# Routed expert products from split parts, in a decoder of several layers on one core

### Which function is being tuned?

```python
x = x + L0_attn(layernorm(x), ...)
x = x + L0_xattn(ctx_512, layernorm(x), ...)
x = x + L0_ffn(layernorm(x), ...)          # the part that changes
x = x + L1_attn(layernorm(x), ...)         # 16 heads, projections of x
x = x + L1_xattn(ctx_512, layernorm(x), ...)
x = x + L1_ffn(layernorm(x), ...)

def _L0_ffn_ref(hidden_states, router_w, gate_up_proj, down_proj, shared_gate_w, shared_up_w, shared_down_w):
    E, H, I = (8, 256, 512)
    ...
    top_vals, top_idx = jax.lax.top_k(logits, TOP_K)      # TOP_K = 1
    ...
    xr = x[None, :, :] * scores.T[:, :, None]
    gate_up = jnp.einsum('eth,ehf->etf', xr, gate_up_proj)
    gate, up = jnp.split(gate_up, 2, axis=-1)
    routed = jnp.einsum('etf,efh->eth', up * jax.nn.silu(gate), down_proj)
    routed_sum = routed.sum(axis=0)
    shared = jax.nn.silu(x @ shared_gate_w) * (x @ shared_up_w) @ shared_down_w
    return (shared + routed_sum).reshape(orig_shape)
```

### What was edited?

For tiles 1 to 14 the gate and up product is made by `product3`: the tile's expert weights are rounded by ScalarE and their remainder taken by VectorE, two tiles ahead, into two pairs of buffers on space that the shared weights and the shared rows held; the turned rows are split in the same way. Tile 0 stays in plain float32. Each tile's rows are loaded one tile sooner. The last shared piece goes ahead of the tiles, the filler products there fall from 16 to 4, and 12 filler products stand behind the shared down product. Some semaphores of small loads are merged, which is left out here.

```diff
+        even_high, even_low = (sb(n, [P, K, 2 * FI], F32R) for n in ("even_high", "even_low"))
+        assert cursor[0] <= at_c
+        cursor[0] = at_xh
+        odd_high, odd_low = (sb(n, [P, K, 2 * FI], F32R) for n in ("odd_high", "odd_low"))
+        expert_high, expert_low = (even_high, odd_high), (even_low, odd_low)
+        cursor[0] = at_xn
+        rows_high, rows_low = (sb(n, [P, 2, K, P], F32R) for n in ("rows_high", "rows_low"))
...
-        BEFORE = 3
+        BEFORE = 4
         WARM = 10
         FILL = 6
-        WAIT_FILL = 16
+        GATHER_FILL = 12
+        WAIT_FILL = 4
...
             sp.wait_ge(scattered, 16 * T)
-            for j in range(3):
+            for j in range(4):
                 load_tile(j)
             for j in range(NSLOT):
-                if j + 3 < NSLOT:
-                    load_tile(j + 3)
+                if j + 4 < NSLOT:
+                    load_tile(j + 4)
...
+            def rows_remainder(j):
+                dve.wait_ge(xgT_out, j + 1)
+                dve.tensor_tensor(rows_low[:, j % 2].rearrange("p k r -> p (k r)"), ps[0][:, 0:E],
+                                  rows_high[:, j % 2].rearrange("p k r -> p (k r)").bitcast(F32), ALU.subtract)\
+                    .then_inc(rows_low_out, 1)
+
+            def expert_remainder(j, k, e):
+                dve.wait_ge(expert_high_ready, K * (j - 1) + k + 1)
+                dve.tensor_tensor(expert_low[j % 2][:, k:k + 1, :], gu[:, ds(e, 1), k, :],
+                                  expert_high[j % 2][:, k:k + 1, :].bitcast(F32), ALU.subtract).then_inc(expert_low_ready, 1)
+
+            def tile_of(j):
+                return dve.value_load(tile_expert[0:1, j:j + 1], min_val=0, max_val=NEXP - 1)
+
+            dve.wait_ge(tile_ready, 1)
+            e = tile_of(1)
+            for k in range(K):
+                expert_remainder(1, k, e)
             for j in range(NSLOT + 2):
                 if j < NSLOT:
                     routed_hidden(j)
+                if j + 1 < NSLOT:
+                    rows_remainder(j + 1)
+                if j + 2 < NSLOT:
+                    e = tile_of(j + 2)
+                    expert_remainder(j + 2, 0, e)
                 if j >= 2:
                     routed_out(j - 2)
-            for i in range(FB + BEFORE, 2 * FB):
-                shared_hidden(i)
+                if j + 2 < NSLOT:
+                    expert_remainder(j + 2, 1, e)
...
+                rows = rows_high if j else xgT
+                act.activation(rows[:, j % 2].rearrange("p k r -> p (k r)"), ps[0][:, 0:E], ACT.Copy).then_inc(xgT_out, 1)
...
+            def expert_rounded(j, k, e):
+                act.activation(expert_high[j % 2][:, k:k + 1, :], gu[:, ds(e, 1), k, :], ACT.Copy).then_inc(expert_high_ready, 1)
+
+            def tile_of(j):
+                return act.value_load(tile_expert[0:1, j:j + 1], min_val=0, max_val=NEXP - 1)
+
+            act.wait_ge(tile_ready, 1)
+            act.wait_ge(gu_in, 16 * NEXP)
+            act.wait_ge(sgu_ready, 2 * FB)
+            e = tile_of(1)
+            for k in range(K):
+                expert_rounded(1, k, e)
             turned_rows(0)
             for j in range(NSLOT + 1):
                 if j < NSLOT:
                     routed_gate(j)
                 if j + 1 < NSLOT:
                     turned_rows(j + 1)
+                if j + 2 < NSLOT:
+                    e = tile_of(j + 2)
+                    expert_rounded(j + 2, 0, e)
                 if j >= 1:
                     turned_hidden(j - 1)
-            for i in range(FB + BEFORE, 2 * FB):
-                shared_gate(i)
+                if j + 2 < NSLOT:
+                    expert_rounded(j + 2, 1, e)
...
+                wait_past(pe, rows_low_out, j - 1)
...
-                for bank in range(2):
-                    for k in range(K):
-                        last = pe.matmul(ps[1 + 4 * (j % 2) + bank][:], xgT[:, j % 2, k, :], gu[:, ds(e, 1), k, bank * FI:(bank + 1) * FI],
-                                         start=(k == 0), stop=(k == K - 1))
+                if j == 0:
+                    for bank in range(2):
+                        for k in range(K):
+                            last = pe.matmul(ps[1 + bank][:], xgT[:, 0, k, :], gu[:, ds(e, 1), k, bank * FI:(bank + 1) * FI],
+                                             start=(k == 0), stop=(k == K - 1))
+                else:
+                    pe.wait_ge(rows_low_out, j)
+                    for bank in range(2):
+                        bc = slice(bank * FI, (bank + 1) * FI)
+                        for k in range(K):
+                            pe.wait_ge(expert_low_ready, K * (j - 1) + k + 1)
+                            last = product3(ps[1 + 4 * (j % 2) + bank][:], rows_high[:, j % 2, k, :], rows_low[:, j % 2, k, :],
+                                            expert_high[j % 2][:, k, bc], expert_low[j % 2][:, k, bc], k == 0, k == K - 1)
                 last.then_inc(gu_done, 1)
                 return e
 
             def turn_hidden(j):
                 pe.wait_ge(rh_ready, j + 1)
                 wait_past(pe, rhT_out, j - 1)
+                if j == 0:
+                    pe.wait_ge(sh_ready, 2 * FB)
...
-            pe.wait_ge(sh_ready, FB + BEFORE)
+            pe.wait_ge(sh_ready, 2 * FB - 1)
...
-                    if b == 1:
-                        pe.wait_ge(sgate_ready, 2 * FB)
...
-            shared_up(2 * FB - 1, (0,))
-            pe.wait_ge(y_out, NSLOT - 1)
-            shared_up(2 * FB - 1, (1,))
-            shared_down_parts(0, FB - 1)
-            pe.wait_ge(sh_ready, 2 * FB)
-            shared_down_parts(FB - 1, FB)
+            shared_down_parts(0, FB)
+            for i in range(GATHER_FILL):
+                pe.matmul(ps[0][:, 0:P], ones[:], ident[:], start=True, stop=True)
             pe.wait_ge(y_out, NSLOT)
             transpose_norm(2 * B, 0)
```

More of the change, by code:

```diff
@@ L158, in decoder @@
         shared_raw = sb("shared_raw", [P, 2, K, FI])
+        cursor[0] = at_s
+        even_high, even_low = (sb(n, [P, K, 2 * FI], F32R) for n in ("even_high", "even_low"))
[5 more added lines that the diff above has]
+        rows_high, rows_low = (sb(n, [P, 2, K, P], F32R) for n in ("rows_high", "rows_low"))
         cursor[0] = at_c
@@ L295, in decoder @@
         ln3_step = sem("ln3_step")
-        rw_in, sd_in, dn_in, zeroed = sem("rw_in"), sem("sd_in"), sem("dn_in"), sem("zeroed")
+        vectors_in, sd_in, dn_in, zeroed = sem("vectors_in"), sem("sd_in"), sem("dn_in"), sem("zeroed")
         lgT_out = sem("lgT_out")
@@ L310, in decoder @@
         yg_added = sem("yg_added")
+        expert_high_ready, expert_low_ready, rows_low_out = sem("expert_high_ready"), sem("expert_low_ready"), sem("rows_low_out")
         head_in = [sem(f"head_in{i}") for i in range(2)]
-        slopes_in, nw_in, wo_in, late_in, fb_in = sem("slopes_in"), sem("nw_in"), sem("wo_in"), sem("late_in"), sem("fb_in")
+        wo_in, late_in, fb_in = sem("wo_in"), sem("late_in"), sem("fb_in")
         whi_ready, vhi_ready, v_split = sem("whi_ready"), sem("vhi_ready"), sem("v_split")
@@ L326, in decoder @@
         wo_used = sem("wo_used")
-        fg_in, facol_in = sem("fg_in"), sem("facol_in")
+        rows_in = sem("rows_in")
         ln45_step = sem("ln45_step")
@@ L424, in _ @@
             sp.dma_start(gam[:, 0:1], a["gamma"].broadcast_to([P, 1])).then_inc(small_in, 16)
-            sp.dma_start(rw[:], a["rw"]).then_inc(rw_in, 16)
-            sp.dma_start(slopes[:], a["slopes"].broadcast_to([P, H1])).then_inc(slopes_in, 16)
-            sp.dma_start(nw[:], a["nw"]).then_inc(nw_in, 16)
+            sp.dma_start(rw[:], a["rw"]).then_inc(vectors_in, 16)
+            sp.dma_start(slopes[:], a["slopes"].broadcast_to([P, H1])).then_inc(vectors_in, 16)
+            sp.dma_start(nw[:], a["nw"]).then_inc(vectors_in, 16)
             for e in range(NEXP - LATE):
@@ L493, in _ @@
                 sp.dma_start(fa[:, i], a["fa"][i].rearrange("(k p) n -> p k n", p=P)).then_inc(fa_in[i], 16)
-            sp.dma_start(fgrow[:], a["fg"].rearrange("(o r) n -> o r n", o=1).broadcast_to([P, 2, E])).then_inc(fg_in, 16)
-            sp.dma_start(facol[:], a["facol"]).then_inc(facol_in, 16)
-            sp.dma_start(fbrow[:], a["fbrow"].rearrange("(o r) n -> o r n", o=1).broadcast_to([P, 2, E])).then_inc(facol_in, 16)
+            sp.dma_start(fgrow[:], a["fg"].rearrange("(o r) n -> o r n", o=1).broadcast_to([P, 2, E])).then_inc(rows_in, 16)
+            sp.dma_start(facol[:], a["facol"]).then_inc(rows_in, 16)
+            sp.dma_start(fbrow[:], a["fbrow"].rearrange("(o r) n -> o r n", o=1).broadcast_to([P, 2, E])).then_inc(rows_in, 16)
             ov = out.rearrange("b (t p) e -> (b t) p e", p=P)
@@ L541, in _ @@
                 pool.tensor_tensor(awl[:, w], aw[:, w], awh[:, w].bitcast(F32), ALU.subtract).then_inc(aw_split, 1)
-            pool.wait_ge(rw_in, 16)
+            pool.wait_ge(vectors_in, 48)
             step(pool.tensor_copy(rwh[:], rw[:]))
```

(13 more changed lines are left out.)

### What does the profiler show before the change?

The page is one execution under the profiler, slowest core; times in us unless marked ns, Lnnn a source line. Parts: engine busy times, 40 slices in busy tenths (PEclk is TensorE's granted clock), DMA queues, the critical chain, the costliest instruction groups (busy, mean ns, idle before and its releaser), DMA issues.

```text
span 675.0 us, 10965 instructions
## 1 busy us (share of the span) xinstructions
PE 642.4 (95%) x3850; PEld 528.8 (78%) x3850; DVE 313.5 (46%) x955; ACT 291.2 (43%) x638; POOL 243.3 (36%) x261
## 2 busy tenths in 40 slices
PE   8978889898989999999999999999999999999997
PEld 5956667676755666788888888888888988799997
DVE  5989988875411111182312121222121212288998
ACT  6478878875312222174332323333333333630452
POOL 7137774531400000054584444444444312241220
PEclk9989999999999999999999999999999999999999
DMA  8350000004931111125202101010100004100001
GB/s 284 125 180 2 2 1 2 1 1 181 370 135 32 47 47 41 39 64 188 64 1 62 40 23 39 23 39 23 39 23 0 0 0 132 41 0 2 0 2 62
DMA packets 25049, 39.80 MB, mean 59 GB/s; under 512 B 3184, under 2 KB 17712, under 8 KB 24880
## 3 DMA queue, kind: packets, MB, share of 16 engines
q1 hardware_dynamic: 24240, 37.17, 16.4%
q0 software_dynamic: 768, 2.10, 1.0%
HBM read 33.23 MB, written 6.03 MB: 58 GB/s over the span
## 4 chain that ended last, share of the span: by engine, by line
PE 69%; DVE 18%; ACT 7%; issue 4%; POOL 2%; DVEq 0%; POOLq 0%; ACTq 0%
PE banks L1469 10%; PE banks L1471 10%; PE banks L1470 10%; PE banks L1699 8%; PE banks L1823 4%; PE banks L1812 4%; PE banks L1715 4%; PE banks L1912 2%; PE banks L1813 2%; PE banks L1824 2%; PE banks L1567 2%; DVE work L756 2%; ACT pr L1265 2%; DVE top L753 1%; PE banks L1560 1%
## 5 line engine op out<-in xcount | busy, mean ns | idle before, releaser
L992 DVE TENSOR_TENSOR masked<-banks,decay 128x512 f32<-128x512 f32 x32 | 22.1, 691 | 143.5 <-PE banks L1813 143.5
L659 POOL TENSOR_TENSOR square_sum<-square_sum,squares 128x512 f32<-128x512 f32 x32 | 41.1, 1285 | 126.2 <-ACT squares L1372 126.2
L1469 PE MATMUL banks<-xh,wh 128*128 128x512 f32 (+1 forms) x200 | 80.3, 401 | 0.2 <-DVE xl L740 0.2
L1471 PE MATMUL banks<-xh,wl 128*128 128x512 f32 (+1 forms) x200 | 77.2, 386 | 0.0
L1470 PE MATMUL banks<-xl,wh 128*128 128x512 f32 (+1 forms) x200 | 77.1, 386 | 0.0
L1699 PE MATMUL banks<-gu,xgT 128*128 x120 | 54.2, 594 | 1.8 <-ACT xgT L1301 1.8
L589 POOL TENSOR_TENSOR qm<-qT,headmask 128x256 f32<-128x256 f32 x64 | 38.6, 617 | 36.3 <-PE banks L1560 34.3
L1001 DVE SCALAR_TENSOR_TENSOR heads<-gd,banks 128x512 f32 (+1 forms) x32 | 22.0, 687 | 62.8 <-PE banks L1824 62.8
L1372 ACT ACTIVATE squares<-banks 128x512 f32<-128x512 f32 x32 | 19.2, 599 | 64.4 <-DVE heads L1001 64.4
L1567 PE MATMUL banks<-ident,pr 128*128 128x128 f32 x192 | 33.0, 282 | 12.3 <-ACT prT L1272 11.6
L1471 PEld LDWEIGHTS banks<-xh,wl 128*128 128x128 f32 x200 | 37.6, 188 | 8.4
(11 more groups left out here) (289 smaller groups left out, 1788.3 us busy)
## 6 DMA issues: line engine op xcount, KB each, us to landing
gu<-in_gu SPq DMA_DIRECT2D x8, 1024.0 KB, 8.7
head_raw<-in_heads SPq DMA_DIRECT2D x16, 384.0 KB, 3.0
dn<-in_dn SPq DMA_DIRECT2D x8, 512.0 KB, 10.6
v_raw<-in_vpairs SPq DMA_DIRECT2D x8, 256.0 KB, 2.6
wo<-in_wo SPq DMA_DIRECT2D x1, 2048.0 KB, 9.5
sorted_in<-zero_row SPq DMA_DIRECT2D x15, 128.0 KB, 3.6
xg<-sorted_in SPq DMA_DIRECT2D x15, 128.0 KB, 2.2
sorted_out<-yb SPq DMA_DIRECT2D x15, 128.0 KB, 1.7
```

The lines of the kernel that those rows point to most:

```text
L659: pool.tensor_tensor(square_sum[:, half], square_sum[:, half], squares[:, half], ALU.add)\
L992: dve.tensor_tensor(masked[:, p, :, 0:S], banks[:, 4:6, 0:S], decay[:, ds(h, 1), :].broadcast_to([P, TB, S]), ALU.mult)
L1469: pe.matmul(dst, lh, rh, start=first, stop=False)
L1471: return pe.matmul(dst, ll, rh, start=False, stop=last)
```

### How long did it take before?

| | us |
|---|---|
| time, median of 3 (678.32 to 678.43) | 678.38 |
| profiled execution: its time, its span | 676.71, 675.0 |
| TensorE busy in the span | 642.4 (95%) |
| VectorE, ScalarE busy in the span | 313.5 (46%), 291.2 (43%) |
| first gate and up product to last down product | 194.16 to 284.05 |
| in 210 to 280 us: TensorE, VectorE, ScalarE busy | 70.00, 13.49, 16.14 of 70 |

### What was predicted before the run?

TensorE was taken to set the pace in the tile loop: 14 times 0.63 us is 8.8 us, less some 1.2 us for the rows' remainder, 7.6 us; with some register-load loss, 671.2 us, range 668.8 to 675.5.

### Faster or slower?

Change in run time: -0.93%.

The changed kernel takes 672.12 us (median of 20 runs, 670.56 to 679.01), the kernel before in the same rounds 678.61 us (677.51 to 685.28): the ratio is 0.9907, with a 95% interval of 0.9885 to 0.9928, or 4.9 to 7.8 us less. 672.12 us lies inside the range given, 0.9 us above the forecast. The profiled execution takes 672.17 us, with a span of 670.3 us.

What follows compares the result with a forecast made beforehand.

Steps and rivals of the forecast that it cites:

- Period from 5.82 to 5.19 us per tile: Tile loop on TensorE: twelve split matmuls at 0.23 us take 2.80 us instead of 3.43 us, so the period falls to 5.19 us.
- The parts fit beside the product: Tile loop: making the parts leaves ScalarE about 3.7 us and VectorE about 4.1 us per tile, both within 5.19 us.
- Register loads as the danger: Tile loop: expert-number loads stall VectorE and ScalarE 2 us per tile, VectorE reaches 6.1 us, kernel about 682 us; slower 0.10.
- Nothing lost ahead of the tiles: Ahead of tiles: last shared piece (2.8 us) replaces 12 of 16 fillers, tile 1's rounding ends in time; nothing counted.
- The rows' remainder costs some 1.2 us: First two tiles, without a down product to hide VectorE's remainder, start about 1 us later each; some 1.2 us subtracted.
- Behind the tiles nothing comes back: Behind the tiles: 2.8 us leave TensorE, but the end waits for the gathers, so they give nothing back.
- the forecast 0.63 us: Tile loop: gain per tile from the split gate and up product, counted 14 times for 8.8 us.

### Why was the prediction right, and which steps were not?

The main cause of the measured gain is the gate and up product of 14 tiles, made of three float32r matmuls in place of one plain float32 matmul. It takes 2.75 us per tile instead of 3.43 us, on the engine that has no gap in the loop. With plain products put back and everything else of the change kept, the kernel took 677.34 us, and 672.17 us with the split ones on the same chip: the split is worth about 5.2 us, most of the 6.5 us that the change gained (678.61 to 672.12 us). It is worth this only with the sooner loads of the rows, as the last step below shows.

- *Period from 5.82 to 5.19 us per tile.* Right. The price came from the shared pieces, which use the same kind of matmul, and was slightly high: the twelve take 2.75 us, not 2.80, and the period is 5.13 us. A plain float32 matmul of 512 columns takes 3.43 / 4 = 0.86 us here, a float32r one 0.23 us, a ratio of 3.7. The Trainium skill, "FP8 and Floating Point Precision", section "TensorE Precision Notes", says that true FP32 takes 4 passes through the array; by that alone three passes would take 3/4 of 3.43, an estimate of 2.57 us. The trace bears out the direction, and the measured 2.75 us decides.
- *The parts fit beside the product.* Right. A rounding of 1,024 columns takes 1.05 us (estimated 1.04) and a remainder 1.22 us (estimated 1.25). In the period from 215.75 to 220.88 us VectorE is busy 3.72 us and ScalarE 3.35 us of 5.13 us (4.1 and 3.7 us were forecast), while TensorE has no gap.
- *Register loads as the danger.* The strongest way to the other side was a stall of 2 us per tile for the expert's number. It does not occur. The load takes a median of 0.28 us in ScalarE's queue and 0.30 us in VectorE's, with two short instructions behind it 0.45 and 0.52 us, beside the engines' own work: from 210 to 270 us ScalarE waits 0.3 us in all for issue, and VectorE not at all.
- *Nothing lost ahead of the tiles.* Wrong. The step compared when the first turned rows would be copied, and tile 0's product does start as forecast, 12.14 us after the sixth shared piece, where it was 11.98 us. But the step did not ask what TensorE does meanwhile. With plain products it was 11.23 us, so some 0.9 us that the rest of the change had gained there were given up: ScalarE rounds tile 1's weights before it copies tile 0's rows, and TensorE worked only 0.56 of 2.50 us; in the profiled execution the granted clock then fell to 0.50, and tile 0's product took 5.39 us instead of 3.70 us. With 12 filler products instead of 4 ahead of tile 0 its product took 3.69 us and the kernel 669.95 us; with the rounding behind the copy, 3.69 us and 669.73 us. Another execution of the changed kernel worked 0.45 of the same 2.50 us, kept its clock there and lost 1.2 us to a fall behind the gathers. So this is a loss of some executions, and what decides between them stays open. The two levels seen, 0.50 and 1.00, are the 1.2 and 2.4 GHz that the Trainium skill's "TensorE: Matmul & The Clock Gate", section "What's actually happening", gives as the clock's two states. The windows of this kernel agree: they show 0.50 and 1.00, and values between them only where the level changes inside a window.
- *The rows' remainder costs some 1.2 us.* Too small. The waits of TensorE ahead of tiles 1 and 2 grew from 0.83 and 0.40 us to 1.72 and 1.33 us, 1.8 us together. Each of the two starts was rightly put about 1 us later, which is 2 us, but the sum took only 1.2 us. From tile 3 on the down product hides it, as forecast.
- *Behind the tiles nothing comes back.* Right. From the last down product to the turned rows of the next norm it is 11.16 us, 10.90 us before: the gathers set it (the addition of the gathered rows waits 4.75 us for them), and the 2.8 us taken from TensorE there bring nothing.
- *The sooner loads.* The prediction gave them no term and saw no condition in them. They are one: with each tile's rows loaded as late as before, the changed kernel takes 687.88 us, more than the kernel before. The copy of a result now stands on VectorE behind weight remainders, so its store goes out later, and the load issued behind that store closes a ring of 6.46 us per tile, more than the 5.82 us that the split was to shorten.

That the sum came out so near is in part luck, since two misses of opposite sign met. From tile 3 to the last down product the loop gained 8.4 us, where twelve times the forecast 0.63 us is 7.6 us. The first three tiles, which by the forecast gain and lose about the same, lost 1.9 us in the profiled execution, the clock's fall among it.

### What carries over to other kernels?

Where TensorE has no gap and the other engines are idle, a plain float32 product is worth splitting into three float32r ones, if the parts can be made ahead. Price it from a split product that the kernel already has. When the helpers get new work, follow their order of work around the loop, since a small copy or load that stood behind nothing now stands behind that work; give the transfer one more tile of lead. Ahead of the loop, ask not only when the first product starts but what TensorE does until then, and put work for the second tile behind what the first one needs.

### What did the runs show of the hardware?

The same idle pattern of TensorE (gaps of 0.68 to 0.81 and 1.25 to 1.38 us around 0.44 us of work) was followed by a granted clock of 0.50 in one execution of the changed kernel and by 1.00 in another, with tile 0's product at 5.39 and 3.69 us; gaps of 0.56 to 0.61 us around as much work were followed by 1.00 in both profiles that have them. Falls of the clock stand in seven of the eight profiles of this case, the kernel before's among them, in different places; their cost went from nothing that shows (44 to 52 us) to 1.7 us (tile 0's product). And an expert's number loaded into a register on ScalarE and VectorE in each tile, 0.28 and 0.30 us in their queues, showed no cost in the loop beyond 0.3 us in 60 us.
